# First attention on four quarters of the array, shorter VectorE routing, and one late key and value tile moved

**Profile.** One profiled execution on the slowest core, in us unless ns is written; L12 is line 12 of the kernel. 1 busy time (PEld: TensorE's weight loads), 2 busy tenths in 40 slices (PEclk: granted clock), 3 DMA queues, 4 the chain that ended last, 5 costly groups with the idle time before them and its releaser, 6 DMA issues.

```text
span 897.0 us, 19708 instructions
## 1 busy us (share of the span) xinstructions
PE 855.2 (95%) x7537; PEld 697.0 (78%) x7537; DVE 439.6 (49%) x900; ACT 346.7 (39%) x567; POOL 291.4 (32%) x412
## 2 busy tenths in 40 slices
PE   5999999699999979999999899999999999999997
PEld 4788878588888857777777688878888788878885
DVE  4898877244444567888888732213222212122112
ACT  3655654233333356766666532321222122211110
POOL 4588876000000577777763231112020002002000
PEclk9999999799999989999999999999999999999999
DMA  8556666686553543554432431110030003001001
GB/s 290 176 199 240 224 208 226 240 282 237 166 165 127 180 147 83 161 159 134 136 80 58 135 106 48 48 33 0 13 118 12 1 12 106 1 30 65 0 1 47
DMA packets 55084, 105.24 MB, mean 117 GB/s; under 512 B 8050, under 2 KB 12146, under 8 KB 54866
## 3 DMA queue, kind: packets, MB, share of 16 engines
q1 hardware_dynamic: 48226, 84.98, 29.3%
q0 software_dynamic: 5120, 16.78, 5.8%
q10 hardware_dynamic: 1648, 2.23, 0.7%
HBM read 67.99 MB, written 35.98 MB: 116 GB/s over the span
## 4 chain that ended last, share of the span: by engine, by line
PE 75%; issue 2%; ACT 2%; DMA 1%; DVE 1%; POOL 1%; SPq 0%; DVEq 0%; ACTq 0%; POOLq 0%
PE c_ps L1237 9%; PE c_ps L1239 9%; PE c_ps L1238 9%; PE c_bank L1749 4%; PE c_bank L1275 3%; PE c_bank L1276 3%; PE c_bank L1281 3%; PE c_bank L1810 3%; PE c_bank L1750 3%; PE c_bank L1754 3%; PE c_ps L1785 2%; PE c_bank L985 2%; PE c_bank L986 2%; PE c_bank L991 2%; PE c_po L985 2%; PE c_po L986 2%
## 5 line engine op out<-in xcount | busy, mean ns | idle before, releaser
L1314 DVE SCALAR_TENSOR_TENSOR d_hid<-c_ps,d_b_up,d_silu 128x512 f32<-128x512 f32 (+1 forms) x44 | 33.0, 750 | 229.9 <-PE c_ps L1239 229.9
L1237 PE MATMUL c_ps<-d_nT_hi,gate_up_hi 128*128 128x512 f32 (+1 forms) x352 | 140.0, 398 | 0.0
L1239 PE MATMUL c_ps<-d_nT_hi,gate_up_lo 128*128 128x512 f32 (+1 forms) x352 | 138.7, 394 | 0.0
L1238 PE MATMUL c_ps<-d_nT_lo,gate_up_hi 128*128 128x512 f32 (+1 forms) x352 | 138.4, 393 | 0.0
L1193 ACT ACTIVATE d_silu<-c_ps,d_b_gate 128x512 f32<-128x512 f32 (+1 forms) x44 | 30.3, 688 | 141.6 <-PE c_ps L1239 141.6
L1153 POOL TENSOR_TENSOR late_x<-late_x,d_b_down 128x512 f32<-128x512 f32 x16 | 21.8, 1395 | 187.6 <-DMA late_x<-x_after_attention 187.6
L1239 PEld LDWEIGHTS c_ps<-d_nT_hi,gate_up_lo 128*128 128x128 f32 (+1 forms) x352 | 65.3, 185 | 16.5
L1238 PEld LDWEIGHTS c_ps<-d_nT_lo,gate_up_hi 128*128 128x128 f32 (+1 forms) x352 | 65.4, 186 | 15.8
L1237 PEld LDWEIGHTS c_ps<-d_nT_hi,gate_up_hi 128*128 128x128 f32 (+1 forms) x352 | 65.3, 186 | 15.3
L1200 ACT ACTIVATE d_hid_hi<-d_hid 128x512 fp32r<-128x512 f32 (+1 forms) x44 | 27.8, 632 | 126.0 <-DVE d_hid L1314 126.0
L1004 ACT ACTIVATE b_rowsT_hi<-c_bank 128x512 fp32r<-128x512 f32 x39 | 23.3, 599 | 85.4 <-PE c_bank L974 85.3
(11 more groups left out here) (297 smaller groups left out, 1959.3 us busy)
## 6 DMA issues: line engine op xcount, KB each, us to landing
b_rows<-expert_rows SPq DMA_DIRECT2D x39, 256.0 KB, 2.7
expert_results<-b_result SPq DMA_DIRECT2D x39, 256.0 KB, 2.5
a_wstage<-L_ffn_W_e SPq DMA_DIRECT2D x16, 512.0 KB
late_x<-x_after_attention SPq DMA_DIRECT2D x28, 256.0 KB, 4.0
c_stage<-gate_up SPq DMA_DIRECT2D x16, 344.0 KB, 3.4
out<-late_x SPq DMA_DIRECT2D x16, 256.0 KB, 2.8
x_after_attention<-late_x SPq DMA_DIRECT2D x12, 256.0 KB, 3.8
c_y_in<-x_after_attention SPq DMA_DIRECT2D x12, 256.0 KB, 2.8
```

Of the source, the lines that this page charges most:

```text
L1237: pe.matmul(bank[0:w, :], gu_hi[:, cols], nT_hi[:, g % 2, k, :], start=k == 0, stop=False)
L1238: pe.matmul(bank[0:w, :], gu_hi[:, cols], nT_lo[:, g % 2, k, :], start=False, stop=False)
L1239: mm = pe.matmul(bank[0:w, :], gu_lo[:, cols], nT_hi[:, g % 2, k, :], start=False, stop=k == KD - 1)
```

**Timings so far.**

| what | value |
|---|---|
| time, median of 3 runs | 904.88 us (904.84 to 909.71) |
| the profiled execution, its own time | 898.77 us |
| span of the profiled execution | 897.0 us |
| PE busy / DVE busy / ACT busy / POOL busy | 855.2 / 439.6 / 346.7 / 291.4 us |
| first attention, all tiles and the late keys and values | until 161.6 us |
| first PE instruction of the expert stage | 166.7 us |
| start of the first scatter of a tile on GpSimd | 44.71, 52.77, 60.66, 68.55, 76.45, 84.43, 92.39, 100.35, 108.33, 116.28, 122.83, 130.87, 140.41, 147.97 us |
| GpSimd waits with VectorE named as releaser | up to 4.28 us each until 43 us; at most 0.16 us from 47 to 122 us; 0.24 to 3.42 us after 125 us |

**Reference program.**

```python
# layer 0: q, k, v = W @ rows + b, over the 64 positions of each batch entry
scores = jnp.einsum('hbdk,hbek->hbde', qh, kh) * scale
p = jax.nn.softmax(scores, axis=-1)
xh = jnp.einsum('hbde,hbek->hbdk', p, vh)
x = x + _proj(Wo, bo, xh.transpose(1, 2, 0, 3).reshape(B, D, L))
# experts
logits = _layernorm(x) @ W_gate + b_gate
_, top_idx = jax.lax.top_k(logits, 2)
y_all = jax.nn.relu(jnp.einsum('bsd,edh->bseh', _layernorm(x), W_e) + b_e)
x = x + jnp.take_along_axis(y_all, top_idx[..., None], axis=2).mean(axis=2)
# layer 1
x = x + _L1_xattn_ref(_layernorm(x), ctx, ctx, Wq, Wk, Wv, Wo)
x = x + _L1_ffn_ref(_layernorm(x), w_gate, b_gate, w_up, b_up, w_down, b_down)
```

**Modification.** The scores of the two batch entries and the products of probabilities and values are written so that four 64 x 64 matmuls in a row use four different quarters of the array, where two quarters took turns before; the scores lie in two banks, and a second output projection matrix with its halves crossed takes the heads that come out crossed. In the routing the offset of the expert's region is added by a third small matmul, the ranks go straight from PSUM into the product, and the sum is written as integers, so that four VectorE operations of each tile become none; the running count `seenb` is added on GpSimd for the tiles up to the fourteenth. Some stages change places. The sixteenth context tile's keys and values are made on TensorE at the head of the expert stage, copied by ScalarE after its first row copy and stored by SP among the first row loads.

```diff
@@ GpSimd of the first attention
+        def add_seen(eng, t):
+            eng.wait_ge(r_made, t + 1)
+            want(eng, seen_ready, t)
+            eng.tensor_tensor(seenb[:, :], seenb[:, :], both[:, :], ALU.add).then_inc(seen_ready, 1)
...
+                if 0 <= m - 3 < TILES - SEEN_LATE:
+                    add_seen(pool, m - 3)
                 if tile(m - 1):
-                    if tile(m - 3):
-                        pool.wait_ge(both_ready, groups_until(m - 2))
                     low_part(m - 1)
@@ ScalarE
+                if tile(m - 2):
+                    keep_xT(m - 2)
                 if tile(m + 1):
                     keep_v(m + 1)
-                if tile(m - 2):
-                    keep_xT(m - 2)
...
-            for i in range(4, KV_LATE):
+            for i in range(4, KV_LATE - 1):
                 keep_kv(i)
@@ TensorE
                 pe.wait_ge(k_kept, t + 1)
                 want(pe, s_shifted, t)
+                want(pe, pt_kept, t)
...
-                            mm = pe.matmul(ps[rows, cols], qT[rows, cols], kT[rows, cols], start=True, stop=True)
+                            at = 64 * (r ^ b)
+                            mm = pe.matmul(pst[at:at + 64, b, 64 * j:64 * j + 64], qT[rows, cols], kT[rows, cols], start=True, stop=True)
...
-                for h in range(H0):
-                    for b in range(2):
-                        rows = slice(64 * b, 64 * b + 64)
-                        mm = pe.matmul(po[rows, h // 4, 65 * (h % 4):65 * (h % 4) + 65], probT[rows, 64 * h:64 * h + 64],
-                                       v[rows, t % 2, h, :], start=True, stop=True)
+                for n in range(H0 // 2):
+                    for cross in range(2):
+                        for b in range(2):
+                            h, rows, at = n + 4 * cross, slice(64 * b, 64 * b + 64), 64 * (b ^ cross)
+                            mm = pe.matmul(po[at:at + 64, cross, 65 * n:65 * n + 65], probT[rows, 64 * (h ^ b):64 * (h ^ b) + 64],
+                                           v[rows, t % 2, h, :], start=True, stop=True)
...
-                pe.matmul(pvy[:, :], wo[:, :], attn[:, :], start=True, stop=True).then_inc(y_made, 1)
+                pe.matmul(pvy[:, 0:256], wo[:, :], attn[:, 0:256], start=True, stop=True)
+                pe.matmul(pvy[:, 256:512], wo_cross[:, :], attn[:, 256:512], start=True, stop=True).then_inc(y_made, 1)
...
+            def make_rank(t):
+                pe.wait_ge(both_ready, t + 1)
+                pe.matmul(pr[:, 0:8], ones[0:1, :], region_row[0:1, :], start=True, stop=False)
+                pe.matmul(pr[:, 0:8], before[:, :], both[:, :], start=False, stop=False)
+                want(pe, seen_ready, t)
+                pe.matmul(pr[:, 0:8], ones[:, :], seenb[:, :], start=False, stop=True).then_inc(r_made, 1)
...
                     transpose_probs(m)
+                if tile(m - 2):
+                    transpose_x(m - 2)
                 if tile(m + 1):
                     make_v(m + 1)
-                if tile(m - 2):
-                    transpose_x(m - 2)
...
-            for i in range(4, KV_LATE):
+            for i in range(4, KV_LATE - 1):
                 make_late_k(i)
                 make_late_v(i)
@@ VectorE
-                dve.tensor_tensor(rank[:, 0:n, :], pr[:, 0:8 * n].rearrange("p (t e) -> p t e", e=8),
-                                  region_at[:, :].rearrange("p (x e) -> p x e", x=1).to_broadcast([P, n, 8]), ALU.add).then_inc(ranked, 1)
-                dve.tensor_reduce(marks[:, :], both[:, 0:n, :].rearrange("p t e -> p e t"), AX.X, ALU.add).then_inc(seen_step, 1)
...
+            def pick_ranks(t):
+                dve.wait_ge(r_made, t + 1)
+                dve.tensor_tensor(picked[:, :, :], pr[:, 0:8].rearrange("p (x e) -> p x e", x=1).to_broadcast([P, 2, 8]),
+                                  hot_kept[:, t, :, :], ALU.mult).then_inc(picked_ready, 1)
+
+            def sum_ranks(t):
+                dve.wait_ge(picked_ready, t + 1)
+                with nc.allow_low_precision(reason="places are whole numbers, one term of each sum is not zero"):
+                    dve.tensor_reduce(ati[:, t, :], picked[:, :, :], AX.X, ALU.add).then_inc(at_ready, 1)
...
-                if g is not None:
-                    mark_experts(g)
-                    add_marks(g)
                 if tile(m):
                     max_scores(m)
                     shift_scores(m)
+                if tile(m - 3):
+                    mark_experts(m - 3)
+                    add_marks(m - 3)
@@ head of the expert stage
+            if b == 4:
+                sp.wait_ge(kv_kept, 1)
+                sp.dma_start(shared["kv"][last, :, :], kv_stage[:, 0:KV_COLS]).then_inc(last_stored, 16)
             if b == 3:
+                sp.wait_ge(kv_made, 1)
                 sp.dma_start(bias[:, :], b_e.rearrange("e h -> (e h)").partition_broadcast(P)).then_inc(bias_loaded, 16)
...
     def tensor(pe):
+        for k in range(KD):
+            pe.matmul(kv_bank[:, 0:P], wk1[:, k, :], ctx_rows[:, k, :], start=k == 0, stop=k == KD - 1)
+        for k in range(KD):
+            mm = pe.matmul(kv_bank[:, P:2 * P], ctx_rows[:, k, :], wv1[:, k, :], start=k == 0, stop=k == KD - 1)
+        mm.then_inc(kv_made, 1)
         pe.wait_ge(const_made, 1)
...
             if b < BLOCKS:
                 keep_high(b)
+            if b == 0:
+                keep_last_kv()
```

More of the change, by code:

```diff
@@ L177, in first_attention @@
     RING = 8
-    GROUPS = tuple((t, 1) for t in range(TILES))
     with ExitStack() as stack:
@@ L181, in first_attention @@
         sb, pb, sem = c.sb, c.pb, c.sem
-        wq, wk, wv, wo = (sb(n, [P, P]) for n in ("wq", "wk", "wv", "wo"))
+        wq, wk, wv, wo, wo_cross = (sb(n, [P, P]) for n in ("wq", "wk", "wv", "wo", "wo_cross"))
         bq, bk = sb("bq", [P, 64]), sb("bk", [P, 64])
@@ L197, in first_attention @@
         top8, chosen = sb("top8", [P, 2, 8]), sb("chosen", [P, TILES, 8], U32)
-        both, rank = sb("both", [P, 4, 8], BF16), sb("rank", [P, 4, 8])
-        picked, marks = sb("picked", [P, 4, 2, 8]), sb("marks", [P, 8])
+        both = sb("both", [P, 8], BF16)
+        picked, region_row = sb("picked", [P, 2, 8]), sb("region_row", [P, 8], BF16)
         ati = sb("ati", [P, TILES, 2], I32)
@@ L211, in first_attention @@
         at_kept2 = sb("at_kept2", [P, 2 * TILES])
-        at_kept, hot_kept = sb("at_kept", [P, TILES, 2]), sb("hot_kept", [P, TILES, 2, 8])
-        pk, pq, pvy, ps, pt, pr = (pb(n) for n in ("pk", "pq", "pvy", "ps", "pt", "pr"))
+        hot_kept = sb("hot_kept", [P, TILES, 2, 8])
+        pk, pq, pvy, pr = (pb(n) for n in ("pk", "pq", "pvy", "pr"))
+        pst = stack.enter_context(nc.psum_tensor("a_pst", [P, 2, 512], F32))
+        ps, pt = pst[:, 0, :], pst[:, 1, :]
         po = stack.enter_context(nc.psum_tensor("a_po", [P, 2, 512], F32))
-        N_CONST = 13
+        N_CONST, SEEN_LATE = 14, 2
         k_consts, q_consts, v_consts, o_consts, gate_consts = (sem(n + "_consts") for n in ("k", "q", "v", "o", "gate"))
@@ L233, in first_attention @@
         mv_ready, mv2_ready, rs_step, rs2_step, rs_ready, rs2_ready = (sem(n) for n in ("mv_ready", "mv2_ready", "rs_step", "rs2_step", "rs_ready", "rs2_ready"))
-        sorted_, found, hot_ready, ranked, seen_step, seen_ready = (sem(n) for n in ("sorted", "found", "hot_ready", "ranked", "seen_step", "seen_ready"))
-        picked_ready, summed_ready, table_step = sem("picked_ready"), sem("summed_ready"), sem("table_step")
+        sorted_, found, hot_ready, seen_ready = (sem(n) for n in ("sorted", "found", "hot_ready", "seen_ready"))
+        picked_ready, table_step = sem("picked_ready"), sem("table_step")
         bg_split, kvw_loaded, kv_made, kv_kept, kv_cleared = (sem(n) for n in ("bg_split", "kvw_loaded", "kv_made", "kv_kept", "kv_cleared"))
@@ L277, in load_consts @@
             def load_consts():
-                sp.wait_ge(zeroed, 4)
+                sp.wait_ge(zeroed, 5)
                 for buf, w, b, bias, loaded in ((wv, "Wv", bv, "bv", v_consts), (wo, "Wo", bo, "bo", o_consts)):
@@ L282, in load_consts @@
                         sp.dma_start(b[64 * half:64 * half + 64, :], a[bias].rearrange("(p a) -> p a", a=1)).then_inc(loaded, 16)
+                for half in range(2):
+                    sp.dma_start(wo_cross[64 * half:64 * half + 64, 64 - 64 * half:128 - 64 * half], a["Wo"]).then_inc(o_consts, 16)
             def load_gate_consts():
@@ L353, in _ @@
                     store_kv(1)
-            for i in range(2, KV_LATE):
+            for i in range(2, KV_LATE - 1):
                 if i + 3 < KV_LATE:
@@ L357, in _ @@
                 store_kv(i)
+            sp.wait_ge(ctxT_loaded[(KV_LATE - 1) % 3], 16 * ((KV_LATE - 1) // 3 + 1))
             sp.wait_ge(front_zeroed, 16)
@@ L363, in _ @@
         def _(pool):
-            for buf in (wk, wv, wq, wo):
+            for buf in (wk, wv, wq, wo, wo_cross):
```

(79 more changed lines are left out.)

18 lines of the change are left out of this document (5 added, 13 removed).

**Estimate beforehand.** The prediction took GpSimd to bound the middle of the first attention, VectorE and TensorE the passes outside it. Terms +1.1 - 4.9 - 2.1 - 0.6 = -6.5 us gave 898.4 us, range 892.5 to 903.5 us.

**Effect.** Slower: a run takes 0.82% more time than it did.

The kernel after takes 913.18 us (median of 9 runs, 910.65 to 918.78), the kernel before on the same chip 905.98 us (9 runs, 903.97 to 909.71). The ratio is 1.0082, with a 95% interval of 1.0064 to 1.01: the change costs 0.8%, about 7 us.

A forecast was written before the change was run, and what follows sets the result against it.

The forecast's parts named there:

- GpSimd sets the pace in the middle: Middle of the first attention: GpSimd's passes follow each other in 7.97 us, waiting at most 0.16 us for VectorE.
- Four quarters halve the scores and the products: First attention, TensorE: 1.15 us of scores halved, and as much of the attention products, 1.1 us saved a tile.
- VectorE saves 0.3 us and 0.4 us of waits: First attention: four VectorE operations of 0.16 us, partly overlapped, save 0.3 us, and its waits on TensorE 0.4 us.
- One more small operation on GpSimd: Middle of the first attention: one added GpSimd operation of 0.12 us, over nine bound passes +1.1 us.
- Seven passes outside the middle: First attention before 45 and after 122 us, paced by VectorE and TensorE: 0.7 us off each pass, -4.9 us.
- The last late store comes 2.1 us earlier: Handover to the expert stage: the last late store goes from 161.23 to 159.10 us, -2.1 us.
- the moved matmuls fit in TensorE's idle time: Handover: the moved matmuls fit in TensorE's idle 6.85 us before the expert rows arrive.
- A higher clock of the first expert block: First expert block: the moved matmuls may bring a higher clock, put at -0.6 us.
- The rival: First attention: GpSimd waits for the rank matmul ahead of its split; ten passes lose 1 us each, about 908 us.

**Why the prediction was right or wrong.**

**The main cause.** The forecast was 898.4 us, 6.5 us less than before; the change made the kernel 7.2 us slower, 913.18 against 905.98. The time rose because the running count of the experts moved to GpSimd, the engine that sets the pace of the first attention, and brought there a wait for TensorE's rank matmul, which everything behind it in GpSimd's program shares. With the count on VectorE again and all else of the change kept, the ratio to before fell from 1.0082 (1.0064 to 1.01) to 1.002 (0.9987 to 1.0053), 5.6 us back. With no change but that wait in the kernel before, it took 913.23 us against 907.17, 6.1 us more. With only the shortened routing, the count on GpSimd in it, it took 915.97 us against 906.99. The wait need not stand ahead of the split of the weights: with the count moved behind it the whole change still took 912.31 us, 1.0057 (1.0026 to 1.0089).

Where the 5.6 us arise is read from one trace of each kernel. In those of the change and of the change with the count on VectorE, the difference up to the last regular scatter (157.14 against 151.74 us) is 5.4 us, in three parts: 1.5 at the first scatter, behind a wait of 3.92 us at 40.95; 2.0 over ten passes, by an operation of 0.2 us in each and one wait of 0.49; and 2.0 in the last three passes, with a wait of 2.67 us at 131.42.

The steps of the prediction, in its order:

1. *GpSimd sets the pace in the middle, at 7.97 us a pass.* Right. Passes were 7.89 to 7.99 us in before, 7.89 with four quarters alone (but for one of 10.2), 7.89 with the whole change but the count on VectorE, and 8.04 with the whole change. With the whole change TensorE and VectorE were each busy for some 6 us less than in before from 46 to 122 us, and just idled longer.
2. *Four quarters halve the scores and the products; VectorE saves 0.3 us and 0.4 us of waits.* Right in the main on durations (1.15 to 0.69 and 0.70 us, not quite half), and worth nothing in time: with the quarters alone the ratio was 0.9993 (0.9972 to 1.0014). VectorE's waits did not shrink. In the change it waits 14.2 us in all for the attention products from 40 to 170 us, before 5.3: an engine with less to do only gets to its wait sooner.
3. *One more small operation on GpSimd, 0.12 us over nine passes, +1.1 us.* The cost of the operation was nearly right: 0.15 us a pass (8.04 against 7.89 with the count on VectorE), 1.4 us over nine. The sum left out the wait that comes with it.
4. *Seven passes outside the middle, in the run-up and at the end, get shorter by 0.7 us each, −4.9 us.* This is the step that failed, and it holds most of the error. It failed twice. The gain wasn't there: even with the count on VectorE, so without the wait, the first scatter stood at 45.25 us against 44.71 in before, the last three passes took 28.79 us against 25.14 (a lucky stretch of that trace), and the kernel was no faster than before (1.002). And the wait was there: the sum took those passes as paced by the work of VectorE and TensorE alone, but there these two run latest, so there the new wait of GpSimd is longest. With the whole change the first scatter stood at 46.72 us and the last three passes took 30.75.
5. *The last late store comes 2.1 us earlier and the moved matmuls fit in TensorE's idle time.* The matmuls did fit: in the trace of the change they took 1.13 and 1.65 us, from 174.47 us on, while the expert rows were on their way. The gain didn't come. With the tile moved alone the kernel took 909.80 us against 906.99 (ratio 1.0025, 1.0004 to 1.0045). From the start of VectorE's counting to the last late store it was 8.0 to 9.6 us in the seven traces with the tile moved and 8.8 to 11.2 in the four without, so a part of the 2.1 us was won there. The prediction left out a wait behind it: in the program the first bias addition of the expert stage waits until every late key and value tile is stored, and the moved one is now stored among the first row loads. With the tile moved alone, and in before:

```profile
187.55 0.69 DVE L1065 TENSOR_TENSOR b_biased<-c_bank,b_bias 128x512 f32<-128x512 f32 x1 [8.86 <-DMA late_keys_values<-a_kT]
```

```profile
176.40 0.69 DVE L1038 TENSOR_TENSOR b_biased<-c_bank,b_bias 128x512 f32<-128x512 f32 x1 [5.84 <-DMA b_bias<-L_ffn_b_e]
```

   All seven traces with the tile moved name its store there, the four others the load of the bias, and the addition came 10.9 to 13.5 us after the first expert rows were transposed, against 9.6 to 11.3. This is where the loss most likely arises; no run changed that wait alone.

6. *A higher clock of the first expert block, −0.6 us.* The clock was higher. In the ten us from the first transposition of expert rows on, the mean granted clock (third number from the end) was 0.78, in before 0.66:

```profile
178.10:188.10 10.00, 9.73 (x40) 7.51 (x40) 1.38 (x2) 2.72 (x8) 0.00 (x0) 0.78 0.95 344
```

```profile
166.74:176.74 10.00, 9.74 (x34) 7.49 (x35) 1.72 (x3) 1.79 (x3) 0.00 (x0) 0.66 0.93 344
```

   It was 0.77 to 1.00 in the seven traces with the tile moved and 0.66 to 0.72 in the four without. Whether it gave 0.6 us isn't shown, since the first bias addition came later all the same (11.1 us after that transposition, before 9.7).

7. *The rival: GpSimd waits for the rank matmul ahead of its split; if TensorE doesn't run ahead, ten passes lose 1 us each, 908 us.* The wait was the right one, but the prediction gave it no term in the sum and no chance of its own, and its range ended at 903.5 us. Its place was wrong too: in the middle TensorE does run ahead, since with the quarters the rank matmul ends 0.1 to 0.3 us before the count, and the loss comes from the run-up, the last passes, and the added operation. With the shortened routing but without the quarters the wait does stand in nearly every middle pass, 0.5 us each, at 8.50 us a pass.

Added up, the forecast and the outcome are 13.7 us apart, and the terms give about that. As an estimate from the timed kernels, 4.9 us are the gain outside the middle that didn't come, 4.5 the cost of the count on GpSimd beyond the 1.1 of the sum, and 4.4 the moved tile (−2.1 forecast, +2.3 measured alone).

The last passes also met a lower clock. The granted clock, windows of 20 us, after first:

```profile
120.00:140.00 20.00, 14.59 (x212) 11.42 (x210) 11.49 (x31) 10.30 (x14) 13.02 (x16) 1.00 0.58 197
140.00:160.00 20.00, 18.88 (x151) 17.04 (x151) 9.05 (x37) 7.66 (x22) 11.38 (x15) 0.74 0.46 159
```

and before:

```profile
120.00:140.00 20.00, 18.64 (x255) 15.54 (x256) 14.31 (x50) 10.26 (x16) 12.79 (x16) 1.00 0.59 200
140.00:160.00 20.00, 18.90 (x159) 17.24 (x158) 14.09 (x71) 10.02 (x39) 11.60 (x13) 1.00 0.73 248
```

The first column after the length is TensorE's busy time, the third from last the clock. In after TensorE was busy for 14.6 of the 20 us up to 140, in before for 18.6, and then after had a stretch at the lower level, 1.2 GHz instead of 2.4. A group of eight matmuls for a late tile of keys and values shows it, in after:

```profile
142.68 2.05 PE L638 MATMUL a_pq<-gu_lo_end,a_xn 128*128 128x128 f32 x8 [0.62 <-issue]
```

and in before:

```profile
136.60 1.06 PE L636 MATMUL a_pq<-gu_lo_end,a_xn 128*128 128x128 f32 x8
```

So a stall of GpSimd in the last passes may be paid for again by the matmuls behind it; no run prices that by itself. The clock can follow from the wait: with nothing changed but GpSimd's wait, it was 0.66 from 140 to 160 us where before kept 1.00. It is not the first cause: the change with its count on VectorE had 0.76 there, and 0.979 in the mean of its executions against 0.978 for the change, and was 5.6 us faster. Making the score matmuls twice to keep TensorE busy gave 919.31 us, not less, but it neither kept the clock up (0.85 from 140 to 160 us) nor left GpSimd's waits as they were.

**What to carry to other kernels.**

An operation that moves to the engine that sets the pace brings its waits with it, and everything behind it in that engine's program waits too; price the wait where its producer runs latest, in the run-up and the last passes, and not only in a middle pass. The small operation of 0.2 us by itself lengthened nine middle passes of this loop by 1.4 us, with its wait it cost 5.6 (2 to 9), and work taken from engines that don't set the pace gave nothing. A counter is better kept on an engine that doesn't set the pace; moving it within the program of the one that does, behind the split, gave nothing back that could be measured. And when work moves past a handover, look for what waits for its result on the far side: here a bias addition waited for the store of the moved tile.

**What the runs showed of the hardware that was not expected.**

- In the change, each indirect DMA of GpSimd has idle time ahead of it for which the profile names no releaser: 0.45 and 0.30 us in every pass, 11.0 us in all from 40 to 170 us, although the engine is the one that sets the pace. GpSimd is busy for 62.59 of 76 us in the middle, 82%, and for 32% of the span. In none of the eleven traces was a middle pass shorter than 7.87 us, however much work TensorE and VectorE had.
- A small VectorE operation that reads two operands from SBUF, the on-chip memory, was held for as long as GpSimd's split of the weights ran. With the count on VectorE, the addition took 0.15 us where no split was running (at 130.60 us) and 1.25 here, and it ended when the split did, as in the other middle passes of that trace:

```profile
95.11 2.37 POOL L412 TENSOR_TENSOR expert_lo<-a_wstage,expert_hi 128x1024 fp32r<-128x1024 f32 x1
...
96.27 1.25 DVE L272 TENSOR_TENSOR a_seenb<-a_seenb,a_both 128x8 bf16<-128x8 bf16 x1
```

  In the middle passes this made it 1.24 us long in the mean, VectorE was busy for 72.3 of 76 us, and the passes still were 7.89 us.
- Some signals from TensorE arrive late. In after VectorE's maximum of the scores starts 2.82 and 2.55 us after its engine went idle, with "remote" as the releaser, while the matmuls that it needs had ended by the (modelled) record:

```profile
129.26 0.69 DVE L729 TENSOR_REDUCE a_smax<-a_pst 128x8 f32<-128x512 f32 x1 [2.82 <-remote]
...
138.67 0.69 DVE L729 TENSOR_REDUCE a_smax<-a_pst 128x8 f32<-128x512 f32 x1 [2.55 <-remote]
```

  Such rows, of 1.7 to 3.2 us, show in nine of the eleven traces, at 87 to 145 us, and two waits of 1.6 us with TensorE's name in that of the tile moved alone; before has none. They may be part of why the trace of before is shorter than all others. Their cause is open.
